# The first sequence in two tiles through the scan stage and the layer input, with a new transfer and step order

### Which function is being tuned?

```python
mod = (silu(c) @ wmod).reshape(32, 6, 1, -1)        # sa, ca, ga, sb, cb, gb
h = layernorm(x) * (1 + ca) + sa
# scan block
x_in, z = split(h @ W_in.T); x_in = tanh(x_in); z = sigmoid(z)
dt = sigmoid((x_in @ W_x.T)[..., :1] * W_dt + b_dt); a = exp(-softplus(dt))
y[t] = a[t] * y[t-1] + (1 - a[t]) * x_in[t]         # along the tokens, from 0
x = x + ga * (layernorm(y * z) * gamma + beta + h)
h = layernorm(x) * (1 + cb) + sb
# two layers, each:
h' = shift_token(h)                                 # half of the channels one token back
q, k, v = split(h' @ wqkv)                          # 8 heads of 64; q, k: l2norm, scales, rotary
h = h + local_attention(q, k, v) @ wo               # window 64, looks one window back
h = h + geglu(layernorm(shift_token(h))) @ w2 + b2
x = x + gb * h
```

### What does the change do?

The scan stage and the layer input (`h_hi`, `h_lo`) go by five parts instead of four sequences. Parts 0 and 1 are tokens 0 to 127 and 128 to 255 of sequence 0; parts 2, 3 and 4 are sequences 1, 2 and 3. The scan of part 1 starts from the last column of part 0, and `q_proj` and `v_proj` of sequence 0 wait for one tile each. The rows in HBM are laid out so that partition p holds tokens p and 128 + p of a sequence side by side. Of the modulation weights the first two blocks come on ScalarE's queue, with the scan stage's input weights behind them, and the other four on SyncE's queue behind the rows. The lists of all four engines are new; some steps change their engine.

```diff
+PARTS = ((0, 0, 1), (0, 1, 2), (1, 0, 2), (2, 0, 2), (3, 0, 2))
...
+        def part(name, v):
+            return ps[:, bank_of[name, v], 0:TILE * len(tiles(v))]
+        def layer_part(i):
+            return (PARTS[i][0], span(i)) if i < len(PARTS) else (i - 1, slice(0, L))
...
-            sp.dma_start(x_row[:, 0], x[0].rearrange("(t p) d -> p t d", p=TILE)).then_inc(sig["row_in0"], 16)
+            sp.dma_start(x_row[:, 0, 0], x[0, :, 0]).then_inc(sig["row_in0"], 16)
             sp.dma_start(idf[:], ident).then_inc(sig["ident_in"], 16)
+            sp.dma_start(x_row[:, 0, 1], x[0, :, 1]).then_inc(sig["row_in1"], 16)
...
-            sp.dma_start(winT[:], w_inT).then_inc(sig["win_in"], 16)
             for b in range(1, SEQS):
-                sp.dma_start(x_row[:, b], x[b].rearrange("(t p) d -> p t d", p=TILE)).then_inc(sig[f"row_in{b}"], 16)
+                sp.dma_start(x_row[:, b], x[b]).then_inc(sig[f"row_in{b + 1}"], 16)
+            sp.dma_start(wmods[:, 2 * D:], wmod[:, 2 * D:]).then_inc(sig["wgate_in"], 16)
...
             def q_proj(u, t):
                 take_bank(f"q_proj{t}", u)
-                pe.wait_ge(sig["h_lo"], u + 1)
+                pe.wait_ge(sig["h_lo"], u + 2 if u else t + 1)
...
-            act.dma_start(wmods[:], wmod).then_inc(sig["wmod_in"], 16)
+            act.dma_start(wmods[:, 0:2 * D], wmod[:, 0:2 * D]).then_inc(sig["wmod_in"], 16)
+            act.dma_start(winT[:], w_inT).then_inc(sig["win_in"], 16)
...
-            def h_low(u):
-                dve.wait_ge(sig["h_hi"], u + 1)
-                v.tensor_tensor(h_lo[:, u % 2, :], X[:, u % SEQS, 0:L], h_hi[:, u % 2, :].bitcast(F32), ALU.subtract)\
+            def h_low(i):
+                u, at = layer_part(i)
+                dve.wait_ge(sig["h_hi"], i + 1)
+                v.tensor_tensor(h_lo[:, u % 2, at], X[:, u % SEQS, at], h_hi[:, u % 2, at].bitcast(F32), ALU.subtract)\
...
+                start = 0.0
+                if PARTS[u][1]:
+                    dve.wait_ge(sig["b_scan"], u)
+                    start = scan_work(u - 1)["decay"][:, TILE - 1:TILE]
+                v.tensor_tensor_scan(B["decay"], B["a"], B["tanh"], start, ALU.mult, ALU.add).then_inc(sig["b_scan"], 1)
```

ScalarE's list up to the point at which both tiles of the first sequence are in `h_hi` (`h_hi.0` before; `h_hi.0` and `h_hi.1` after), then the steps that follow it at once:

```diff
-        table_gelu.0 half_tanh.0 table_exp.0 b_ln0.0 b_rstd0.0 table_gelu.0 b_tanh.0 b_dt.0 b_decay.0 b_gate.0
-        table_exp.0 b_ln0.1 b_rstd0.1 b_ln0.2 b_ln0.3 b_sq1.0 b_rstd0.2 b_rstd0.3 b_xs.0 b_ln1.0 b_rstd1.0
-        table_gelu.0 b_tanh.1 b_gate.1 b_tanh.2 b_dt.1 b_sq2.0 b_decay.1 b_gate.2 b_dt.2 b_decay.2 table_exp.0
-        b_ln2.0 b_rstd2.0 b_sq1.1 b_xs.1 b_hB.0 b_ln1.1 h_hi.0 w1_hi.0 b_rstd1.1 wq_hi.1 qk_sq0.0 b_sq1.2 b_xs.2
+        table_gelu.0 half_tanh.0 table_exp.0 b_ln0.0 b_rstd0.0 b_ln0.1 b_rstd0.1 b_h.0 b_ln0.2 b_h.1 b_rstd0.2
+        table_gelu.0 b_tanh.0 table_exp.0 b_ln0.3 b_rstd0.3 table_gelu.0 b_gate.0 b_h.2 b_dt.0 b_decay.0
+        b_tanh.1 b_xs.0 b_gate.1 b_dt.1 b_xs.1 b_decay.1 b_h.3 b_tanh.2 b_sq1.0 b_gate.2 b_tanh.3 b_dt.2
+        b_gate.3 b_decay.2 b_dt.3 b_decay.3 b_sq1.1 table_exp.0 b_ln1.0 b_ln0.4 b_xs.2 b_rstd1.0 b_ln1.1
+        b_rstd0.4 b_rstd1.1 b_sq2.0 w1_hi.0 b_sq1.2 b_ln2.0 b_rstd2.0 b_h.4 b_ln1.2 b_sq2.1 b_rstd1.2 h_hi.0
+        b_xs.3 b_ln2.1 b_xs.4 b_rstd2.1 table_gelu.0 b_tanh.4 h_hi.1 qk_sq0.0 b_dt.4 b_sq2.2 b_gate.4 b_decay.4
```

More of the change, by code:

```diff
@@ new lines @@
+    "vector": """
+        consts_set.0 silu_set.0 b_stats.0 mod_first.0 centre_set.0 b_stats.1 b_aggr.0 b_xn0.0 b_aggr.1 b_stats.2
+        vec_set.0 b_xn0.1 b_aggr.2 b_stats.3 b_xn0.2 b_stats.4 outer_set.0 b_aggr.3 mod_set.0 b_xn0.3 b_w.0
+        b_a.0 b_scan.0 b_g.0 b_w.1 b_a.1 b_scan.1 b_g.1 b_aggr.4 b_a.2 b_w.2 b_w.3 wq_hi.0 b_scan.2 b_xn1.0
+        b_xn1.1 b_x1.0 b_g.2 b_xn0.4 b_x1.1 b_a.3 wq_lo.0 b_scan.3 b1_set.0 b_xn2.0 b_hB.0 w1_lo.0 h_lo.0 b_g.3
+        b_xn1.2 b_xn2.1 b_x1.2 b_hB.1 wq_hi.1 h_lo.1 rot_u0.0 qk_ss0.0 b1_set.1 rot_w0.0 b_xn2.2 qk_clip0.0
+        qk_ss1.0 rot_u1.0 rot_w1.0 qk_clip1.0 b_a.4 b_xn1.3 b_w.4 b_x1.3 qk_na0.0 qk_na1.0 b_scan.4 qk_nb1.0
+        qk_nb0.0 b_g.4 qk_nc0.0 qk_nc1.0 rot1.0 rot_u0.1 rot_w0.1 b_xn2.3 rot_u1.1 qk_ss0.1 qk_ss1.1 qk_clip0.1
+        rot_w1.1 qk_clip1.1 s_max0.0 b_xn1.4 v_sb0.1 qk_na0.1 qk_na1.1 qk_nb0.1 qk_nb1.1 qk_nc1.1 s_max1.0
+        s_rec0.0 qk_nc0.1 b_x1.4 rot_u0.2 rot_w0.2 qk_ss0.2 s_rec1.0 kT0.1 qk_ss1.2 rot_u1.2 b_xn2.4 qk_clip1.2
+        qk_clip0.2 b_hB.4 w1_lo.1 s_max0.1 rot_w1.2 s_max1.1 pT10.0 qk_na0.2 qk_na1.2 qk_nb0.2 qk_nb1.2 rot1.2
+        qk_nc0.2 q_unit0.2 k_unit0.2 s_rec1.1 s_rec0.1 qk_nc1.2 oT1.0 rot_u0.3 rot_w0.3 q_unit1.2 x_attn.0
+        qk_ss0.3 rot_u1.3 rot_w1.3 qk_clip0.3 qk_ss1.3 c_z.0 c_na.0 pT01.1 qk_clip1.3 c_nb.0 c_xn.0 qk_na0.3
+        s_max1.2 qk_na1.3 qk_nb0.3 qk_nb1.3 qk_nc0.3 qk_nc1.3 k_unit0.3 s_max0.2 s_rec1.2 x_attn.1 kT0.3
+        s_norm1.2 s_rec0.2 kT1.3 qT0.3 v_sb1.3 c_act0.0 c_act2.0 pT11.2 c_act1.0 pT01.2 s_max1.3 c_z.1 x_ffn.0
+        c_na.1 h_hi.5 s_max0.3 oT1.2 c_nb.1 s_rec1.3 oT0.2 c_xn.1 s_norm1.3 s_rec0.3 c_hi.1 x_attn.2 rot_u1.4
+        rot_w1.4 qk_ss1.4 c_act2.1 c_act1.1 c_act0.1 pT01.3 qk_ss0.4 x_ffn.1 qk_clip1.4 rot_u0.4 c_na.2
+        qk_clip0.4 c_z.2 c_nb.2 c_xn.2 qk_na0.4 rot_w0.4 qk_nb0.4 rot0.4 qk_nc0.4 qk_na1.4 rot_u0.5 rot_w0.5
+        qk_nb1.4 rot_u1.5 qk_nc1.4 x_attn.3 c_act2.2 rot_w1.5 c_act1.2 c_act0.2 s_max0.4 qk_ss1.5 qk_ss0.5
+        c_na.3 x_ffn.2 c_z.3 c_nb.3 qk_clip0.5 qk_clip1.5 c_xn.3 s_rec0.4 h_lo.7 s_norm0.4 qk_na1.5 qk_na0.5
+        s_max1.4 qk_nb0.5 qk_nb1.5 pT01.4 qk_nc1.5 qk_nc0.5 rot_u1.6 rot_w1.6 qk_ss1.6 kT0.5 s_rec1.4 rot_u0.6
+        qk_ss0.6 c_act2.3 c_act0.3 c_act1.3 rot_w0.6 qk_clip1.6 qk_clip0.6 s_max0.5 x_ffn.3 pT11.4 qk_na1.6
+        qk_na0.6 h_lo.8 qk_nb0.6 qk_nb1.6 qk_nc0.6 qk_nc1.6 s_max1.5 k_unit1.6 s_rec0.5 q_unit0.6 oT1.4 qk_ss1.7
+        rot_u1.7 s_rec1.5 qk_clip1.7 x_attn.4 rot_w1.7 rot_u0.7 qk_ss0.7 rot_w0.7 qk_na1.7 qk_clip0.7 qk_nb1.7
+        rot0.7 qk_nc1.7 qk_na0.7 s_max1.6 qk_nb0.7 c_z.4 c_na.4 qk_nc0.7 s_max0.6 c_nb.4 q_unit0.7 s_rec1.6
+        c_xn.4 v_sb1.7 x_attn.5 s_rec0.6 kT0.7 pT11.6 pT10.6 s_max0.7 pT01.6 pT00.6 c_z.5 s_max1.7 oT1.6 oT0.6
+        s_rec0.7 c_na.5 s_norm0.7 c_nb.5 s_rec1.7 x_attn.6 s_norm1.7 pT01.7 c_xn.5 pT11.7 pT10.7 c_lo.5 c_act0.4
+        oT0.7 c_na.6 c_z.6 c_act1.4 c_act2.4 c_nb.6 x_attn.7 c_act0.5 c_xn.6 c_hi.6 c_act1.5 c_act2.5 x_ffn.4
+        o_comp.0 c_na.7 c_z.7 c_nb.7 c_xn.7 c_act2.6 c_lo.7 x_ffn.5 c_act0.6 c_act1.6 o_comp.1 c_act2.7 c_act1.7
+        c_act0.7 x_ffn.6 o_comp.2 x_ffn.7 o_comp.3""",
@@ L297, in cols, with span, tiles, one @@
             return slice(L * b, L * b + L)
-        def scan_work(u):
-            return {n: work[:, u, k, :] for k, n in enumerate(("dev", "rstd", "tanh", "decay", "gate", "a"))}
+        def span(v):
+            return slice(TILE * PARTS[v][1], TILE * PARTS[v][2])
+        def tiles(v):
+            return range(PARTS[v][1], PARTS[v][2])
+        def one(v):
+            return slice(PARTS[v][0], PARTS[v][0] + 1)
+        def part_cols(v):
+            b, lo, hi = PARTS[v]
+            return slice(L * b + TILE * lo, L * b + TILE * hi)
+        def scan_work(v):
+            return {n: work[:, PARTS[v][0], k, span(v)] for k, n in enumerate(("dev", "rstd", "tanh", "decay", "gate", "a"))}
+        def part(name, v):
+            return ps[:, bank_of[name, v], 0:TILE * len(tiles(v))]
+        def layer_part(i):
+            return (PARTS[i][0], span(i)) if i < len(PARTS) else (i - 1, slice(0, L))
         def halves(u):
             return ((slice(0, 64), X[0:64, u % SEQS, 0:L]), (slice(64, 128), X[64:128, u % SEQS, 1:L + 1]))
+        def part_halves(v):
+            b, lo, hi = PARTS[v]
+            return ((slice(0, 64), X[0:64, b, TILE * lo:TILE * hi]), (slice(64, 128), X[64:128, b, TILE * lo + 1:TILE * hi + 1]))
         def residual(name, u):
@@ L402, in b_rows @@
                 pe.wait_ge(sig["b_xn0"], u + 1)
-                for t in range(TILES):
-                    last = nc.tensor.transpose(seq("b_T0", u)[:, TILE * t:TILE * t + TILE], x_row[:, u, t, :], idf[:])
+                for k, t in enumerate(tiles(u)):
+                    last = nc.tensor.transpose(part("b_T0", u)[:, TILE * k:TILE * k + TILE], x_row[:, PARTS[u][0], t, :], idf[:])
                 last.then_inc(sig["b_T0"], 1)
@@ L410, in b_mean @@
                 pe.wait_ge(sig["b_g" if k == 1 else "b_x1"], u + 1)
-                src = scan_work(u)["gate"] if k == 1 else X1[:, cols(u)]
-                mm(seq(f"b_mean{k}", u), centre[:], src, start=True, stop=True).then_inc(sig[f"b_mean{k}"], 1)
+                src = scan_work(u)["gate"] if k == 1 else X1[:, part_cols(u)]
+                mm(part(f"b_mean{k}", u), centre[:], src, start=True, stop=True).then_inc(sig[f"b_mean{k}"], 1)
             def b_var(u, k):
@@ L418, in b_var @@
                 sq = scan_work(u)["tanh" if k == 1 else "rstd"]
-                mm(seq(f"b_var{k}", u), avg[:], sq, start=True, stop=True).then_inc(sig[f"b_var{k}"], 1)
```

(60 more changed lines are left out.)

165 lines of the change are left out of this document (70 added, 95 removed).

### Where does the old version spend its time?

How to read it: one execution, slowest core, us unless ns; L and a number is a source line. 1 busy time by engine, 2 the same in 40 slices (tenths; PEclk the granted TensorE clock), 3 DMA queues, 4 the chain that set the end, 5 groups by cost and what they waited for, 6 DMA issues and landing times.

```text
span 210.7 us, 5542 instructions; the slowest of 8 cores (209.2 to 210.7 us)
## 1 busy us (share of the span) xinstructions
PE 192.0 (91%) x1898; PEld 147.3 (70%) x1898; DVE 177.7 (84%) x394; ACT 174.6 (83%) x513; POOL 93.1 (44%) x79
## 2 busy tenths in 40 slices
PE   6897788988679999999999999988899999999992
PEld 6584566756557768877878877866677877967761
DVE  1776865889999989989888999999999778875595
ACT  5368977899999999599897879998986998978940
POOL 0001068719384778243581297176596562001000
PEclk9999957999999999999999999999999999999999
DMA  5896040001020002000100020200000200020012
GB/s 142 237 286 210 2 149 5 0 0 44 9 50 5 2 3 50 5 0 20 38 2 0 3 50 3 50 2 3 2 3 0 53 5 0 3 50 3 0 35 71
DMA packets 5278, 8.38 MB, mean 40 GB/s; under 512 B 1025, under 2 KB 3074, under 8 KB 5250
## 3 DMA queue, kind: packets, MB, share of 16 engines
q1 hardware_dynamic: 5106, 7.63, 13.3%
q10 hardware_dynamic: 144, 0.39, 0.6%
HBM read 5.40 MB, written 0.52 MB: 28 GB/s over the span
## 4 chain that ended last, share of the span: by engine, by line
PE 70%; DVE 11%; ACT 10%; issue 5%; DMA 2%; DVEq 0%; SPq 0%; ACTq 0%
PE ps L545 7%; PE ps L510 6%; PE ps L469 5%; PE ps L501 5%; PE ps L594 4%; PE ps L526 4%; PE ps L569 3%; PE ps L447 3%; PE ps L530 2%; ACT prob L741 2%; PE ps L449 2%; PE ps L448 2%; PE ps L570 2%; PE ps L571 2%; DMA x_row<-in_x 2%
## 5 line engine op out<-in xcount | busy, mean ns | idle before, releaser
L741 ACT ACTIVATE prob<-ps,nmax 128x128 f32<-128x128 f32 x128 | 45.1, 398 | 2.2 <-PE ps L510 1.3
L1270 POOL TENSOR_TENSOR qk_u<-qk_u,rn 128x512 f32<-128x512 f32 x27 | 28.4, 1073 | 26.4 <-DVE rn L1053 26.4
L741 ACT ACTIVATION_READ_ACCUMULATOR prob<-ps,nmax 128x1 f32 x128 | 30.6, 239 | 0.0
L1274 POOL TENSOR_TENSOR prob<-prob,lrec 128x1024 f32<-128x1024 f32 x13 | 24.6, 1897 | 10.3 <-DVE lrec L1074 9.5
L1262 POOL TENSOR_TENSOR qk_u<-qk_u,qk_w 128x1024 f32<-128x1024 f32 x10 | 23.7, 2374 | 7.0 <-DVE qk_w L1105 7.0
L1093 DVE TENSOR_TENSOR qk_u<-ps,rot 128x1024 f32<-128x1024 f32 x16 | 19.5, 1219 | 2.9 <-ACT qk_sq L687 2.8
L1067 DVE TENSOR_REDUCE nmax<-ps 128x8 f32<-128x1024 f32 x16 | 19.5, 1217 | 1.7 <-PE ps L501 1.7
L1105 DVE TENSOR_TENSOR qk_w<-ps,rot 128x512 f32<-128x512 f32 x32 | 20.4, 680 | 0.0
L687 ACT ACTIVATE qk_sq<-ps 128x1024 f32<-128x1024 f32 x16 | 16.8, 1057 | 3.3 <-PE ps L449 3.3
L469 PE MATMUL ps<-idf,qk_u 128*128 128x128 f32 x128 | 18.1, 277 | 1.4 <-DVE qk_w L1105 0.8
L1035 DVE TENSOR_REDUCE ss<-qk_sq 128x16 f32<-128x1024 f32 x16 | 19.2, 1203 | 0.1
(11 more groups left out here) (151 smaller groups left out, 514.4 us busy)
## 6 DMA issues: line engine op xcount, KB each, us to landing
V<-V SPq DMA_DIRECT2D x16, 128.0 KB, 2.3
wq<-in_wqkv SPq DMA_DIRECT2D x2, 768.0 KB, 6.9
w1s<-in_w SPq DMA_DIRECT2D x2, 341.0 KB, 10.6
x_row<-in_x SPq DMA_DIRECT2D x4, 128.0 KB, 4.2
X<-in_xT SPq DMA_DIRECT2D x1, 512.0 KB, 6.4
wos<-in_wo SPq DMA_DIRECT2D x1, 512.0 KB, 7.8
outT<-X SPq DMA_DIRECT2D x4, 128.0 KB, 2.0
wmods<-in_wmod ACTq DMA_DIRECT2D x1, 384.0 KB, 3.1
```

The costliest lines, as they stand in the source:

```text
L741: last = f(prob[:, t, h, :], ps[:, bank_of[f"s_mm{t}", u] + h // 4, o], ACT.Exp, bias=nmax[:, t, h:h + 1], accum_out=lsum[:, t, h:h + 1])
L1270: g.tensor_tensor(x, x, r, ALU.mult).then_inc(sig[f"{'qk'[which]}_unit{t}"], 1)
L1274: g.tensor_tensor(prob[:, t], prob[:, t], lrec[:, t, :].unsqueeze(2).broadcast_to([128, HEADS, 128]), ALU.mult).then_inc(sig[f"s_norm{t}"], 1)
```

### How long did it take before?

| What | Before |
|---|---|
| time, median of 3 runs | 212.79 us (212.2 to 214.5) |
| the profiled execution: time / span of the slowest core | 212.45 us / 210.7 us |
| TensorE (PE) busy | 192.0 us, 91% |
| VectorE (DVE) busy | 177.7 us, 84% |
| ScalarE (ACT) busy | 174.6 us, 83% |
| GpSimd (POOL) busy | 93.1 us, 44% |
| chain that ended last | PE 70%, DVE 11%, ACT 10%, issue 5%, DMA 2% |

### What happened to the run time?

The kernel now needs 3.6% more time.

The kernel became slower: 220.75 us, median of 4 runs (219.57 to 222.7), against 212.77 us for the kernel before (4 runs as well); the ratio is 1.036, with a 95% interval from 1.029 to 1.043. The profiled execution took 221.23 us, with a span of 219.3 us on its slowest core (before 212.45 us and 210.7 us).

The account below looks back on a forecast made before the run. It took ScalarE and VectorE, busy 19.42 and 19.02 of 20 us from 40 to 60 us, to hold TensorE back. A net gain of 3.3 - 1.0 = 2.3 us gave 210.4 us, range 206.5 to 215.0 us.

Parts of the forecast that it names:

- The first sequence has both tiles projected about 1 us later.: Start of attention: VectorE's weight split and another weight step come ahead, so the first sequence's projections end about 1 us later.
- ScalarE has 3.3 us less to do behind the first tile's layer input, and this is won if it lasts until TensorE is full.: ScalarE behind the first tile's layer input: steps shed or done earlier, less normalisation steps staying, about 3.3 us less.
- The strongest way to the other side: the moved and doubled instructions cost VectorE some 3 us, 215.5 us.: Rival, 40 to 60 us: full VectorE pays some 3 us, attention starts later, 215.5 us; slower by over 1%: 0.23.
- TensorE is full from 150 to 190 us, no order gains there.: Late in the kernel, 150 to 190 us: TensorE is busy throughout, so no order of steps gains there.

### Why was the prediction wrong?

The prediction was faster, 210.4 us (its terms, 212.79 - 2.3, give 210.5); the kernel takes 220.75 us. The main cause of the outcome is the new step order: it brings the first sequence to its projections 8.8 us later, and the slowest core is as late at the end. The mark used here is the start of ScalarE's squares of the projected q and k. For the second tile of the first sequence they start at 43.85 us instead of 35.08, 8.77 us later; the last residual is 8.66 us later. Three measurements stand behind this.

- It is the lists, not the split. With the split and the old lists the kernel took 214.37 us, with the new lists and no split 226.04 us, with both 220.75 us, before 212.77 us. Both kernels with the new lists also have the new transfers of the modulation weights. When the part of these that lands late was moved to the other queue, so that TensorE no longer waited for it, the first normalisation came as far behind the first logarithm (18.13 us) as without the move (18.12 us).
- A late start goes through whole. That same move delayed the first logarithm by 3.17 us against a kernel that was otherwise the same; every later mark shifted with it, and the last residual came 3.24 us later. In the kernel with the split alone the second tile's squares were 2.03 us late and the last residual 2.59 us.
- Of the lag, 5.80 us are there at the first normalisation (23.58 us instead of 17.78). Six other kernels with the new lists up to the first projection have it at 23.2 to 24.5 us (a seventh, whose start was 3.2 us late, at 27.5 us), with the split or without it; the two kernels with the split and the old lists up to there have it at 18.4 and 18.7 us. In ScalarE's new list the tanh steps of the second and third sequence, and two more table loads of 1.28 us, stand ahead of it; that this grouping is the reason is read from the list and the timeline, as no run changed it alone.

Point by point:

- "The first sequence has both tiles projected about 1 us later." This is the step that failed: it was 8.8 us. It was estimated by adding up the steps ahead. That left out that an engine's list is worked off in order, so that a step waiting for another engine holds up all that stand behind it. ScalarE was idle for 4.93 us while TensorE ran idle products and the first layer's bias product ahead of the product that ScalarE waited for. TensorE then waited 1.29 us, until 34.11 us, for a reload of weights that the first projection doesn't need. With the weight steps of both layers moved away, both tiles were projected 4 us earlier; the rest of the 8.8 us was still there.
- "ScalarE has 3.3 us less to do behind the first tile's layer input, and this is won if it lasts until TensorE is full." ScalarE did have less: in the 50 us from the second tile's squares on it is busy for 40.30 us instead of 47.88, so the term was even too small. On the slowest core it was worth next to nothing: from these squares to the last residual it is 171.97 us before and 171.86 us after. On the other seven cores it is 172.01 to 172.38 us before and 168.52 to 171.72 us after, so there a part of the gain was real, up to 3.5 us. Two things worked against it. VectorE is busy for 47.80 of the 50 us before and for 47.84 after: it was as full as ScalarE, and taking work from one of them left the other full. And the slowest core ran the second sequence's projection partly at TensorE's lower clock (0.83 granted from 50 to 60 us, 1.00 on the core that was fastest), which put 1.5 us more between the first and the second sequence.
- "The strongest way to the other side: the moved and doubled instructions cost VectorE some 3 us, 215.5 us." The side was right and the way was not the main one. VectorE has 4.6 us more to do, but the doubled instructions are 0.6 us of it, and the split with the old lists costs 1.8 us in all; its first logarithm is already 1.84 us late, since it waits for the second tile's rows.
- "TensorE is full from 150 to 190 us, no order gains there." TensorE was full there again: it was busy for 38.82 of 40 us.

What stays open is how the 8.66 us divide between the grouping of the scan steps and the weight steps, and whether the lag of the first sequence would be enough by itself to make the end late. With the weight steps moved behind the first projections, both tiles were projected 4 us earlier and the kernel still took 222.48 us. Of the 4.07 us, 2.50 were gone at the next sequence, behind the 24 small products that now took 3.32 us in one piece; the other 1.57 us went on VectorE, ahead of the fourth sequence's projection, where two of the moved weight steps stood in a stretch that was full. So a gain of the first sequence alone did not reach the end, and no run has the steps in a place where they cost nothing. Kernels joined from halves of both lists took 221.8 to 227.7 us, with new waits at the joints, and don't answer it. Whether the new order behind the first projections costs something by itself is open for the same reason.

### What carries over to other kernels?

In a kernel whose stages pass the first unit on from engine to engine, ask when this unit reaches the stage that stays full. Here a start that was 3.2 us late was 3.2 us late at the end, and the 8.8 us lost ahead of the projections were missing at the end of the slowest core, while 7.6 us less work for ScalarE behind them, beside a VectorE that stayed full, brought nothing on that core and up to 3.5 us on others. The reverse did not hold: 4 us won for the first unit were lost again by steps that had been moved in front of later units. Before a step is put ahead in an in-order list, ask what it waits for and who stands behind it: a product of 1.33 us with a semaphore shared by a late transfer kept TensorE from its next step until 34.11 us. When the metric is the slowest core, look at the others too before a term is called worthless. And when several lists change with a restructuring, measure the restructuring with the old lists too: it was worth one run, and here it told more than seven runs that moved single steps or a transfer, or joined halves.

### What was not expected of the hardware?

A transfer of 256 KB, moved from its place behind the rows on one queue to the other queue, where it was issued at 1.66 us, delayed a 64 KB transfer on the first queue, issued at the same time as before (1.64 us), from 3.5 to 6.8 us after its issue. The twelve products of one column each that make a bias took 1.33 us in one place of the changed kernel, where the granted clock was 1.00 (2.4 GHz) behind a wait of 1.29 us, and 2.28 us in another, where it was 0.50 (1.2 GHz) behind a wait of 2.23 us and 2.48 us of idle products.
